# Attention stage: shared PSUM bank reassigned at a fixed four-slot spacing, first-pass matmuls moved to the end of each slot

**Trace summary.** One profiled execution on the slowest core, in us unless ns is written; L12 is line 12 of the kernel. 1 busy time (PEld: TensorE's weight loads), 2 busy tenths in 40 slices (PEclk: granted clock), 3 DMA queues, 4 the chain that ended last, 5 costly groups with the idle time before them and its releaser, 6 DMA issues.

```text
span 3099.9 us, 62403 instructions
## 1 busy us (share of the span) xinstructions
PE 2589.9 (84%) x21968; PEld 1881.4 (61%) x21968; DVE 1937.3 (62%) x5809; ACT 1470.8 (47%) x2778; POOL 1291.8 (42%) x1816
## 2 busy tenths in 40 slices
PE   4888888888888888789799369999999997997991
PEld 2555555555555555478688346666666665886881
DVE  3556565656565556388566646666667655885666
ACT  1434444444444444366355335565555654664551
POOL 0334343333333333367566532433324321774662
PEclk9989898989898988867699769999899997677996
DMA  6223232323232322011133300000000000112335
GB/s 148 42 43 45 40 47 38 50 39 49 39 47 40 45 42 43 21 40 47 57 91 89 119 21 2 2 2 2 2 2 2 2 2 2 46 47 66 89 89 178
DMA packets 118421, 140.68 MB, mean 45 GB/s; under 512 B 21452, under 2 KB 79953, under 8 KB 118000
## 3 DMA queue, kind: packets, MB, share of 16 engines
q1 hardware_dynamic: 101232, 102.68, 17.7%
q0 software_dynamic: 16896, 34.12, 3.3%
HBM read 45.85 MB, written 40.54 MB: 28 GB/s over the span
## 4 chain that ended last, share of the span: by engine, by line
PE 64%; DVE 19%; ACT 7%; issue 6%; DMA 1%; SPq 1%; POOL 1%; DVEq 1%; ACTq 0%; POOLq 0%
PE psum L448 7%; PE psum L515 6%; PE psum L573 4%; DVE state L1763 3%; PE psum L554 3%; PE psum L1186 3%; PE psum L1560 3%; PE psum L623 3%; DVE psum L457 2%; PE psum L1160 2%; PE psum L1161 2%; PE psum L1162 2%; PE psum L1608 2%; DVE x_sb L1333 2%; PE psum L1174 2%
## 5 line engine op out<-in xcount | busy, mean ns | idle before, releaser
L525 ACT ACTIVATE probs_t<-psum 128x512 f32<-128x512 f32 (+1 forms) x768 | 403.2, 527 | 697.2 <-PE psum L515 690.7
L457 DVE CUSTOM_DVE_ANT_0 psum<-psum,causal 128x512 f32<-128x512 f32 (+3 forms) x1024 | 479.6, 515 | 210.6 <-PE psum L448 208.6
L534 POOL TENSOR_SCALAR_AFFINE_SELECT probs_t<-probs_t 128x256 f32<-128x256 f32 x512 | 189.7, 406 | 741.7 <-ACT probs_t L525 741.7
L448 PE MATMUL psum<-ls,qs 96*128 96x512 f32 (+3 forms) x1024 | 363.7, 400 | 147.0 <-DVE mx_raw L457 139.7
L448 PEld LDWEIGHTS psum<-ls,qs 96*128 96x128 f32 x1024 | 206.9, 218 | 378.2 <-DVE mx_raw L457 256.6
L515 PE MATMUL psum<-qs,ls 98*128 98x512 f32 (+3 forms) x1024 | 349.3, 385 | 8.9 <-DMA qs<-neg_row 4.7
L1295 POOL DMA_INDIRECT y_tok<-yb,xb x272 | 267.3, 983 | 176.3 <-issue 128.0
L963 POOL DMA_INDIRECT x_slot<-pay,pos_i x256 | 253.5, 990 | 96.0 <-issue 74.8
L515 PEld LDWEIGHTS psum<-qs,ls 98*128 98x128 f32 x1024 | 223.6, 219 | 51.8 <-DMA qs<-neg_row 17.1
L573 PE MATMUL psum<-probs_t,lat_tok 128*32 128x512 f32 (+3 forms) x2048 | 185.5, 459 | 0.0
L2001 POOL TENSOR_SCALAR dt_r<-dt_v 128x128 f32<-128x128 f32 x16 | 9.2, 578 | 418.7 <-DVE dt_v L1684 418.7
(11 more groups left out here) (334 smaller groups left out, 6909.7 us busy)
## 6 DMA issues: line engine op xcount, KB each, us to landing
qs<-q_h SPq DMA_DIRECT2D x128, 256.0 KB, 6.0
xb<-x_slot SPq DMA_DIRECT2D x272, 66.0 KB
qs<-q_l SPq DMA_DIRECT2D x64, 256.0 KB, 5.7
y<-y_tok SPq DMA_DIRECT2D x32, 512.0 KB, 3.5
y_tok<-yb,xb POOLq DMA_INDIRECT x272
x_sb<-in_x SPq DMA_DIRECT2D x16, 256.0 KB, 5.5
x_slot<-pay,pos_i POOLq DMA_INDIRECT x256, 2.3
out<-x_sb SPq DMA_DIRECT2D x16, 256.0 KB, 2.9
```

What stands on the lines that cost most here:

```text
L448: last = pe.matmul(o[:, at:at + w_q], qs[0:3 * LD, h, qt * P:(qt + 1) * P], ls[b % 2][0:3 * LD, 0:w_q], start=(at == 0), stop=True, skip_g ...
L457: last = dve.tensor_tensor_reduce(out=bank[n % 3][:, at:at + w_q], in0=bank[n % 3][:, at:at + w_q], in1=causal[:, L - w_q:L], scale=1.0, s ...
L525: act.activation(probs_t[:, i % 2, h % HG, UNIT_AT[k]:UNIT_AT[k] + UNIT_COLS[k]], bank[3 + m % 2][:, 0:UNIT_COLS[k]], ACT.Exp).then_inc(s[ ...
L534: last = pool.affine_select(out=p[:, :, at:at + P], in_=p[:, :, at:at + P], compare_op=ALU.is_ge, fill=0.0, base=0, pattern=[[0, 2], [1, P ...
```

**Timings so far.**

| | before |
|---|---|
| median of 3 runs (lowest to highest) | 3111.44 us (3100.47 to 3124.52) |
| profiled execution, its own time / span | 3101.67 us / 3099.9 us |
| mean granted TensorE clock | 0.863 |
| busy: PE / DVE / ACT / POOL | 2589.9 / 1937.3 / 1470.8 / 1291.8 us |
| first-pass reduction, L457, DVE | 479.6 us busy, 210.6 us idle before it |
| first-pass matmuls, L448, PE | 363.7 us busy, 147.0 us idle before them |
| exponentials, L525, ACT | 403.2 us busy, 697.2 us idle before them |
| loads `qs<-q_h` and `qs<-q_l` | 6.0 and 5.7 us from issue to landing (median) |

**Computes.**

```python
x = x + _L0_attn_a_ref(_layernorm(x), Wq, Wkv_down, Wk_up, Wv_up, Wout)
# inside: 16 heads of 64, latent width 32
q_blhd = jnp.einsum('bld,dhk->blhk', x_bld, Wq)
latent_bll = jnp.einsum('bld,dc->blc', x_bld, Wkv_down)
k_blhd = jnp.einsum('blc,chk->blhk', latent_bll, Wk_up)
v_blhd = jnp.einsum('blc,chk->blhk', latent_bll, Wv_up)
attn = jnp.einsum('bqhd,bkhd->bhqk', q_blhd, k_blhd) / jnp.sqrt(HD)
attn = jax.nn.softmax(jnp.where(mask, attn, neg_inf), axis=-1)   # causal
y_blhd = jnp.einsum('bhqk,bkhd->bqhd', attn, v_blhd)
return jnp.einsum('bqhd,hdo->bqo', y_blhd, Wout)
...
x = x + _L0_ffn_ref(_layernorm(x), ...)
x = x + _L0_attn_b_ref(_layernorm(x), ...)
x = x + _L0_ffn_ref(_layernorm(x), ...)
```

**Change tried.** The slots of the six projections, of the layer norm and of its transposes move, so that `ln_bank` changes its user every fourth slot; the latent by token becomes item 2 in place of item 1. VectorE evicts the low part of a projection two slots after the matmuls, not one. ScalarE does evictions before the exponential of a slot, not after it. TensorE issues the first-pass unit at the end of each slot, not at its start. The second and third part of the product with the latents come a slot later (VALUES at 36, 38, 39); the reciprocals are spread over three slots; the normalisation is a slot later; and the output projection goes group by group, each behind its own normalisation, not tile by tile behind all of them. The waits follow the new order.

```diff
@@ -365,9 +365,14 @@
         GROUPS = SEQS * G
         PAIR_U = GU // 2
 
+
+
+        TOK = 2
+        GROUP_OF = {1: 0, 3: 1, 4: 2, 5: 3}
+
         def lo_done(b, item):
 
-            return b * LO_ITEMS + (item if item < 2 else item - 1)
+            return b * LO_ITEMS + (item + 1 if item < TOK else item)
 
         def proj_tensor(pe, b, item):
             if item == 0:
@@ -375,28 +380,31 @@
             elif item == 1:
                 if b:
                     pe.wait_ge(s["neg_cp"], (b - 1) * G + 2)
+                pe.wait_ge(s["q_lo"], lo_done(b, 0))
+            elif item == TOK:
+                if b:
+                    pe.wait_ge(s["neg_cp"], (b - 1) * G + 3)
                 else:
-                    pe.wait_ge(s["q_lo"], 1)
-            elif item == 2:
-                pe.wait_ge(s["q_hi"], b * A_ITEMS + 2)
-            elif item == 3 and b:
-                pe.wait_ge(s["neg_cp"], (b - 1) * G + 3)
-            elif item == 4 and b:
-                pe.wait_ge(s["neg_cp"], b * G)
-            elif item == 5:
-                pe.wait_ge(s["neg_cp"], b * G + 1)
-            if item > 1:
-                pe.wait_ge(s["q_lo"], lo_done(b, item))
+                    pe.wait_ge(s["q_lo"], lo_done(0, 1))
+            elif item == 3:
+                pe.wait_ge(s["q_hi"], b * A_ITEMS + 3)
+            elif item == 4:
+                pe.wait_ge(s["q_lo"], lo_done(b, 3))
+                if b:
+                    pe.wait_ge(s["neg_cp"], b * G)
+            else:
+                pe.wait_ge(s["q_lo"], lo_done(b, 4))
             if item == 0:
                 last = mm3(pe, ln_bank[0:3 * LD, :], wkv_h[:, 0:3, :].rearrange("p r c -> p (r c)"),
                            wkv_l[:, 0:3, :].rearrange("p r c -> p (r c)"), xh[0][:, :], xl[0][:, :])
-            elif item == 1:
+            elif item == TOK:
                 for t in range(QT):
                     c = slice(t * P, (t + 1) * P)
                     last = mm3(pe, ln_bank[:, t * LD:(t + 1) * LD], xh[0][:, c], xl[0][:, c],
                                wkv_h[:, 0, :], wkv_l[:, 0, :])
             else:
-                c = slice((item - 2) * P, (item - 1) * P)
+                g = GROUP_OF[item]
+                c = slice(g * P, (g + 1) * P)
                 last = mm3(pe, ln_bank[:, :], wq_h[:, c], wq_l[:, c], xh[0][:, :], xl[0][:, :])
             last.then_inc(s["q_mm"], 1)
 
@@ -408,13 +416,13 @@
                     act.wait_ge(s["t_mm"], (b - 1) * UPS)
                 act.activation(ls[par][0:64, :], ln_bank[0:64, :], ACT.Copy)
                 act.activation(r_h[64:96, :], ln_bank[64:96, :], ACT.Copy).then_inc(s["q_hi"], 1)
-            elif item == 1:
+            elif item == TOK:
                 if b > 1:
                     act.wait_ge(s["pv_mm"], (b - 1) * G)
                 act.activation(lat_tok[par][:, :, :], ln_bank[:, 0:QT * LD].rearrange("p (t c) -> p t c", t=QT),
                                ACT.Copy).then_inc(s["q_hi"], 1)
             else:
-                g = item - 2
+                g = GROUP_OF[item]
                 if b or g:
                     act.wait_ge(s["q_dma"], (b * G + g) * 16 * Q_DMAS)
                 act.activation(q_h[:, :], ln_bank[:, :], ACT.Copy).then_inc(s["q_hi"], 1)
@@ -427,8 +435,9 @@
             else:
                 dve.tensor_tensor(q_l[:, :], ln_bank[:, :], q_h[:, :], ALU.subtract).then_inc(s["q_lo"], 1)
 
-        def proj_sync(sp, b, g):
-            sp.wait_ge(s["q_lo"], lo_done(b, g + 3))
+        def proj_sync(sp, b, item):
+            g = GROUP_OF[item]
+            sp.wait_ge(s["q_lo"], lo_done(b, item))
             if b:
                 sp.wait_ge(s["t_mm"], (b - 1) * UPS + (g + 1) * GU)
             for r, part in enumerate((q_h, q_l, q_h)):
@@ -472,18 +481,18 @@
         def neg_tensor(pe, i):
             b, g = divmod(i, G)
             pe.wait_ge(s["mx_step"], 2 * i + 2)
+            if i:
+                pe.wait_ge(s["neg_cp"], i)
             if g == 0:
                 pe.wait_ge(s["q_lo"], lo_done(b, 5))
-            elif b == SEQS - 1:
-                pe.wait_ge(s["q_lo"], lo_done(b, 6))
-            elif g == 1:
+            elif b + 1 < SEQS and g == 1:
+                pe.wait_ge(s["q_lo"], lo_done(b + 1, 0))
+            elif b + 1 < SEQS and g == 3:
+                pe.wait_ge(s["q_lo"], lo_done(b + 1, 3))
+            elif b + 1 < SEQS:
                 pe.wait_ge(s["q_lo"], lo_done(b + 1, 1))
-            else:
-                pe.wait_ge(s["q_lo"], lo_done(b + 1, g + 1))
             if g >= 2 and b:
                 pe.wait_ge(s["x_done"], b)
-            if i:
-                pe.wait_ge(s["neg_cp"], i)
             for t in range(QT):
                 last = pe.transpose(ln_bank[0:2 * HG, t * P:(t + 1) * P],
                                     mx2[:, t, :, :].rearrange("p s j -> p (s j)").bitcast(F32), ident[:, :])
@@ -583,9 +592,9 @@
                 act.wait_ge(s["o_mm"], b)
             act.activation(y_n[:, g, :], bank[5][:, :], ACT.Copy).then_inc(s["y_ev"], 1)
 
-        def inverse_vector(dve, b, half):
+        def inverse_vector(dve, b, tiles):
             dve.wait_ge(s["rs_mm"], (b + 1) * G)
-            for c in (2 * half, 2 * half + 1):
+            for c in tiles:
                 dve.reciprocal(xn[:, c, :], bank[6][:, c * P:(c + 1) * P]).then_inc(s["r_step"], 1)
 
         def inverse_scalar(act, b):
@@ -612,17 +621,17 @@
             dve.wait_ge(s["y_ev"], b * G + g + 1)
             dve.tensor_tensor(y_n[:, g, :], bank[6 - g % 2][:, :], y_n[:, g, :], ALU.mult).then_inc(s["y_norm"], 1)
 
-        def out_tensor(pe, b, tiles):
-            if 0 in tiles:
-                pe.wait_ge(s["y_norm"], (b + 1) * G)
+        def out_tensor(pe, b, groups):
+            if 0 in groups:
                 pe.wait_ge(s["neg_cp"], min((b + 1) * G + 2, GROUPS))
                 if b + 2 < SEQS:
-                    pe.wait_ge(s["q_lo"], lo_done(b + 2, 3))
-            for t in tiles:
-                for g in range(G):
+                    pe.wait_ge(s["q_lo"], lo_done(b + 2, 1))
+            for g in groups:
+                pe.wait_ge(s["y_norm"], b * G + g + 1)
+                for t in range(QT):
                     last = pe.matmul(ln_bank[:, t * P:(t + 1) * P], y_n[:, g, t * P:(t + 1) * P], wvo[:, g, :],
-                                     start=(g == 0), stop=(g == G - 1))
-            if QT - 1 in tiles:
+                                     start=(g == 0 and t == 0), stop=(g == G - 1), skip_group_check=True)
+            if G - 1 in groups:
                 last.then_inc(s["o_mm"], 1)
 
         def out_vector(dve, b):
@@ -632,12 +641,14 @@
                               ALU.add).then_inc(s["x_done"], 1)
 
 
+
         NEG_PE, NEG_ACT, NEG_SP = 13, 14, 15
         PAIR_AT = (24, 30)
-        SUM_AT, PV_AT, Y_AT = 34, 36, 39
-        PROJ_AT = {4: (0, 4), 16: (0, 5), 22: (1, 0), 27: (1, 1), 29: (1, 2), 40: (1, 3)}
-        LN_AT = {"stats": 6, "rstd": 9, "norm": 13, "turn": 19, "hi": 20, "lo": 21}
-        INV_AT, INV_HI, INV_LO, SPREAD_AT, NORM_AT, OUT_AT = 72, 74, 75, 76, 77, 81
+        SUM_AT, PV_AT, Y_AT = 34, (36, 38, 39), 40
+        PROJ_AT = {5: (0, 4), 9: (0, 5), 21: (1, 0), 29: (1, 1), 41: (1, 2), 45: (1, 3)}
+        LN_AT = {"stats": 4, "rstd": 7, "norm": 12, "turn": 17, "hi": 18, "lo": 19}
+        INV_AT = {72: (0,), 73: (1,), 74: (2, 3)}
+        INV_HI, INV_LO, SPREAD_AT, NORM_AT, OUT_AT = 75, 76, 77, 78, 81
         TAIL = OUT_AT + 4 - UPS
 
         def has_before(b):
@@ -672,8 +683,6 @@
             max_tensor(pe, 0)
             max_tensor(pe, 1)
             for n in range(SLOTS + TAIL):
-                if n + 2 < SLOTS:
-                    max_tensor(pe, n + 2)
                 if 0 <= n - LAG < SLOTS:
                     turned_tensor(pe, n - LAG)
                 if (i := of_group(n, NEG_PE)) is not None:
@@ -683,30 +692,32 @@
                 if (i := of_group(n, SUM_AT + 1)) is not None:
                     sums_tensor(pe, i, 1)
                     sums_tensor(pe, i, 2)
-                for d, tiles in enumerate(([(0, 0)], [(1, 640)], [(2, 1024), (3, 512)])):
-                    if (i := of_group(n, PV_AT + d)) is not None:
+                for at, tiles in zip(PV_AT, ([(0, 0)], [(1, 640)], [(2, 1024), (3, 512)])):
+                    if (i := of_group(n, at)) is not None:
                         values_tensor(pe, i, tiles)
                 if (step := proj_at(n, 0)) is not None:
                     proj_tensor(pe, *step)
                 if (b := ln_at(n, "turn")) is not None:
-                    pe.wait_ge(s["q_lo"], b * LO_ITEMS)
+                    pe.wait_ge(s["neg_cp"], (b - 1) * G + 1)
                     ln_turn_tensor(pe, b)
                 for g in range(G):
                     if (b := of_seq(n, SPREAD_AT + g)) is not None:
                         spread_tensor(pe, b, g)
-                for d, tiles in enumerate(((0, 1), (2,), (3,))):
```

(29 more changed lines are left out.)

**After the run.** New time over old: 0.9387, so faster.

| | before | after |
|---|---|---|
| median (lowest to highest), 10 runs each | 3101.36 us (3093.18 to 3124.52) | 2915.70 us (2903.35 to 2926.02) |
| ratio | | 0.9387, 95% interval 0.9361 to 0.9414 |
| span of the profiled execution | 3099.9 us | 2911.8 us |
| mean granted clock | 0.863 | 0.884 |

The account below looks back on a forecast made before the run. TensorE was taken to set the pace in attention. Stalls behind VectorE -120 us, clock -50 us and a new collision +24 us made -146 us, hence 2965 us, range 2900 to 3050 us.

Parts of the forecast that it names:

- the mechanism: Attention: VectorE stands at a projection's low part, waiting for ScalarE's exponential (149.3 us over 62 waits), and so stalls TensorE.
- The stalls: Attention, TensorE waiting for VectorE at first-pass matmuls and the reciprocals' spread: three quarters of 160 us goes, -120 us.
- The new collision: Attention: item 5's eviction waits for the load after item 4, 1.5 us a sequence, +24 us over 16 sequences.
- The clock: Attention, TensorE: fewer pauses give back 40% of the about 130 us that full clock would save, -50 us.
- The way to the other side: Attention: ScalarE's load wait piles up exponentials, late first pass starves VectorE; gain eaten up, about 3150 us; slower 0.05.

**Why the prediction was right.**

The measured 2915.7 us lies in the range of 2900 to 3050 us, 49 us below the forecast 2965 us; 10 us of that come from the base, 3111.4 us of three runs where ten gave 3101.4 us. The direction and the mechanism were right. All three terms of the sum were too small, and as they err to opposite sides, their errors partly cancel; so far the nearness of the time is luck.

| | forecast | measured in the attention stage |
|---|---|---|
| TensorE's stalls behind VectorE | -120 us | -152 us |
| new stall behind the load | +24 us | +73.5 us |
| other idle time of TensorE | none | +16 us |
| clock | -50 us | about -91 us |
| rest of TensorE's busy time | none | about -27 us |

The stage went from 1254 to 1074 us. With some 6 us in the stages behind, this is the 186 us between the medians.

**Main cause.** The attention stage works in 768 short steps, the slots, and a projection is written out twice in it: ScalarE writes the high part, VectorE then what is left, the low part. Before the change VectorE stood at the low part of each projection until ScalarE had finished an exponential and then the high part (149.3 us in all). Its row maxima came late, and TensorE found the banks of its first-pass scores, from which the maxima are taken, still full (139.2 us). The order of work inside a slot is enough for the whole gain. Early evictions alone, put into the old kernel, took it from 3108 to 2978 us, and this is the largest part. The first-pass matmuls at the end of the slot, alone, took it to 3042 us. The two together took it to 2922 us, as far as the whole change (2916 us).

The late first pass and the new slot table (the slots at which projections, layer norm, reciprocals and output are hung) stand in for one another. Beside early evictions the late first pass brings 2.0% of the time before in the old table (ratio 0.9574 to 0.9372) and 0.5% in the new one (0.9437 to 0.9387). Beside early evictions the new table brings 1.4% where the first pass is early (0.9574 to 0.9437), and nothing measurable where it is late. Early evictions keep most of their worth in every setting: 4.3% alone, 4.2% beside the late first pass, 3.4% in the changed kernel, where taking them out costs 103 us. They are two edits, ScalarE's order and VectorE's low part a slot later, and which of them counts was not separated.

**The stalls: -120 us forecast.** It was expected that three quarters of the 160 us behind VectorE would go. Nearly all of it went: at the first pass 139.2 us fell to 0.4 us, at the spread of the reciprocals 20.9 to 7.8 us. That VectorE's layer norm and reciprocals would keep a quarter of the stalls alive did not come true. Both were moved or spread out as well, and VectorE is busy 594 of 800 us after the change. In the old table with both orders 52.5 us at the first pass stay, so part of this is the new table's doing.

**The new collision: +24 us forecast.** That the projections of the last two head groups, items 4 and 5, stand too close for the load between them was seen ahead, but at 1.5 us a sequence it was three times too small. TensorE stalled 73.5 us there in all, up to 5.2 us at a time. The sizing took one load's 6.0 us against about 5 us of slots. But the load is three transfers issued one after another, 0.56 to 0.60 us each, and they start only after the low part, which the change itself moved a slot later. In one sequence it is 10.3 us from the start of item 4's high part to the landing that lets item 5 in. With separate buffers for item 5 the stall fell to 2.7 us and the kernel to 2799 us: this one wait costs the changed kernel 117 us, 72 us of idle time and 43 us of matmuls at half clock.

**The clock: -50 us forecast.** The forecast had 130 us to be won by full clock throughout, and counted 40% of it. The first figure was nearly right: TensorE was busy 285.7 us of the stage at half clock, and half of that is 143 us. The share was too low: after the change 103.8 us are left at half clock, so the clock gave back about 91 us, and with the load stall gone too 17.9 us are left. (The last step tests this working: it gives 43.0 us, and the busy time fell by 43.1 us.) TensorE's busy time fell by 118 us, more than the clock explains; the rest, about 27 us, was in no term. Some of it comes from the late first pass: put alone into the old kernel it lowers the busy time from 1072.8 to 1053.0 us at an unchanged clock of 0.88. Why is not shown.

What held the clock down in the changed kernel were the stalls behind the load. In each of fifteen sequences the granted clock falls to half 1.8 to 3.0 us after a stall of 4.4 to 5.2 us begins, and right behind the 4.94 us stall a matmul of 512 columns took 0.80 us instead of 0.45. Without these stalls the stage's clock rose from 0.93 to 0.99. The Trainium skill, in "TensorE: Matmul & The Clock Gate", section "HAM oscillation — how this bites in real kernels", describes this pattern, waits that let the clock fall to half so that the work behind them runs slow; for the load stall the trace agrees. In the kernel before, the pauses were short, mostly 1 to 2 us, and which of them cost it the clock is open.

**The way to the other side** was that ScalarE's wait for the load would pile up exponentials, stall TensorE and VectorE by 5 us and more a sequence, and eat the gain. Stalls of nearly that size did come: 7.44 us of ScalarE, 6.80 us of VectorE and 4.94 us of TensorE in the sequence looked at. They did not eat the gain, because they come once in a sequence and cost TensorE 73.5 us in all, against 115 stalls and 139.2 us at the first pass before. That the late first pass would starve VectorE did not come true: its wait for first-pass scores fell from 208.6 to 147.7 us, though with the late first pass alone in the old kernel it rose to 244.7 us.

**The slot table** was given no separate term. Beside both orders its net share is nil within the intervals (ratio 0.9372 without it, 0.9387 with it), because it removes most of the stalls of 52.5 us and 14.1 us and brings the one of 73.5 us. The table alone, and each of its parts (spacing, reciprocals, output by group), were not tried.

**What to carry to other kernels.**

When engines run fixed lists in step, look for an instruction that stands at the head of its list waiting for a third engine: move the short producer ahead of the long work on its own engine, and the consumer a step later. Before two users of one staging buffer are drawn closer, count the whole round, from the first write to the last landing of all transfers that read it, against the slots at the speed they will have once the stalls are gone. And look at the clock beside the idle time: what a microsecond of removed idle time brought more in faster matmuls went here from 0.1 us (late first pass alone) over 0.6 us (the load stall) to 1.5 us (the whole change), so one price for all pauses does not hold. Last, try parts of a change together as well as alone: two of them can do the same job, and either then looks worthless where the other is in.

**What the runs showed of the hardware that was not expected.**

The granted clock does not follow from the share of idle time. These are the attention stages of all kernels, with the same matmuls; time at half clock is from the clock events of the traces:

| kernel | TensorE idle | granted clock | at half clock |
|---|---|---|---|
| before | 14.4% | 0.88 | 304 us |
| late first pass alone | 11.8% | 0.88 | 297 us |
| changed, evictions as before | 11.9% | 0.89 | 266 us |
| early evictions alone | 10.4% | 0.91 | 212 us |
| changed | 11.1% | 0.93 | 140 us |
| changed, first pass early | 10.9% | 0.94 | 133 us |
| both orders, old table | 10.5% | 0.96 | 96 us |
| changed, own buffers for item 5 | 4.9% | 0.99 | 21 us |

With 10.4% and 10.5% idle the clock was 0.91 and 0.96, so how the pauses lie matters and not only their sum. With own buffers for item 5 the clock was 1.00 over 800 us with 3% idle. The stages behind, unchanged, had 0.85 in the kernel before, the changed one and the one with own buffers, and took 1789, 1783 and 1784 us: running attention nearly at full clock neither helped nor hurt them.
